# Narrow attention heads: keys read from their own 32 rows, four-step split of the maxima, powers moved by DMA

**Profile.** The page is one execution under the profiler, slowest core; times in us unless marked ns, Lnnn a source line. Parts: engine busy times, 40 slices in busy tenths (PEclk is TensorE's granted clock), DMA queues, the critical chain, the costliest instruction groups (busy, mean ns, idle before and its releaser), DMA issues. The chain is left out here.

```text
span 851.9 us, 19736 instructions; the slowest of 8 cores (845.1 to 851.9 us)
## 1 busy us (share of the span) xinstructions
PE 724.4 (85%) x7765; PEld 505.3 (59%) x7765; DVE 630.3 (74%) x1264; ACT 519.0 (61%) x1174; POOL 403.0 (47%) x431
## 2 busy tenths in 40 slices
PE   6878999899899989898988997698958777688873
PEld 4754676577557656665775576466747564244561
DVE  3559977996888799689959982355998539799455
ACT  3326876777677777767767864456835446266632
POOL 1507755673666467456736750506992255400000
PEclk9799999999999999999999998898987687599997
DMA  8311101050106013210501010303002010100000
GB/s 236 116 33 45 41 8 28 18 158 20 45 2 176 1 45 88 91 44 2 175 3 44 8 41 1 99 2 81 2 0 50 1 52 20 31 1 2 1 1 12
DMA packets 18604, 38.85 MB, mean 46 GB/s; under 512 B 6216, under 2 KB 12360, under 8 KB 16464
## 3 DMA queue, kind: packets, MB, share of 16 engines
q1 hardware_dynamic: 18512, 37.59, 15.7%
HBM read 24.21 MB, written 0.26 MB: 29 GB/s over the span
## 5 line engine op out<-in xcount | busy, mean ns | idle before, releaser
L1015 POOL TENSOR_TENSOR wb_work<-wb_work,wb_tab 128x256 f32<-128x256 f32 x192 | 158.6, 850 | 53.6 <-DVE wb_work L941 53.1
L762 PE MATMUL bank<-wb_w_qkv,wb_ysh 128*128 128x512 f32 x192 | 103.3, 621 | 5.2 <-DVE wb_ysh L1085 3.6
L1020 POOL TENSOR_TENSOR wb_work<-wb_work 128x512 f32<-128x512 f32 x48 | 63.3, 1320 | 73.3 <-DVE wb_work L949 72.4
L861 ACT ACTIVATE wb_work<-bank 128x512 f32<-128x512 f32 x96 | 56.9, 593 | 55.3 <-PE bank L762 54.7
L949 DVE TENSOR_TENSOR wb_work<-wb_work,wb_tab 128x512 f32<-128x512 f32 x96 | 81.5, 849 | 0.2
L1026 POOL TENSOR_TENSOR wb_pr<-wb_pr,wb_den 128x512 f32<-128x512 f32 x48 | 50.0, 1042 | 52.3 <-DVE wb_den L971 52.3
L768 PEld LDWEIGHTS bank<-ident,wb_work 128*128 128x128 f32 x384 | 44.6, 140 | 50.4 <-DVE wb_work L954 26.5
L935 DVE TENSOR_REDUCE wb_ss<-wb_work 128x8 f32<-128x512 f32 x96 | 65.2, 679 | 12.2 <-ACT wb_work L861 12.2
L941 DVE SCALAR_TENSOR_TENSOR wb_work<-wb_rn,bank 128x512 f32<-128x512 f32 x96 | 65.1, 678 | 10.4 <-ACT wb_rn L867 8.4
L768 PE MATMUL bank<-ident,wb_work 128*128 128x128 f32 x384 | 59.8, 278 | 9.2 <-DVE wb_work L954 9.2
L898 ACT ACTIVATE wb_pt<-bank 64x512 f32<-64x512 f32 x96 | 56.3, 587 | 6.3 <-PE bank L804 5.8
(11 more groups left out here) (477 smaller groups left out, 1799.5 us busy)
## 6 DMA issues: line engine op xcount, KB each, us to landing
wb_w_qkv<-in_L_ffn_Wqkv SPq DMA_DIRECT2D x6, 1536.0 KB, 8.5
wb_vs<-wb_v SPq DMA_DIRECT2D x12, 768.0 KB, 5.2
wb_w_o<-in_wb_wo SPq DMA_DIRECT2D x6, 512.0 KB, 9.4
wb_w<-in_L_ffn_W SPq DMA_DIRECT2D x6, 341.0 KB, 9.6
wb_vs<-wb_v SPq DMA_DIRECT2D x12, 128.0 KB, 5.8
wb_w<-in_wb_w SPq DMA_DIRECT2D x6, 192.0 KB, 9.7
sk_operands<-sk_PQ SPq DMA_DIRECT2D x2, 512.0 KB, 5.4
wb_scales<-in_wb_scales SPq DMA_DIRECT2D x6, 128.0 KB, 6.7
```

Source lines behind the costliest of these rows:

```text
L762: e.matmul(self.B[n % 2][:, :], self.ysh[:, 128 * t:128 * t + 128], w.w_qkv[:, l % 2, f:f + 512], start=True, stop=True).then_inc(self.qk. ...
L861: e.activation(self.sq[:, n % 2, :], self.B[n % 2][:, :], ACT.Square).then_inc(self.squared.sem, 1)
L1015: a = e.tensor_tensor(rb[:, :, o:o + 32], hat[:, :, s:s + 32], tab[:, l % 2, 2 * j + 1, t:t + 1, o:o + 32].to_broadcast([128, 8, 32]), ALU ...
L1020: e.tensor_tensor(ra, ra, rb, ALU.add).then_inc(self.rotated[0].sem, 1)
```

**Timings so far.**

- time, median of three runs: 854.35 us (853.9 to 854.97)
- time of the profiled execution: 853.69 us
- its span, slowest core: 851.9 us (845.1 to 851.9 us over the cores)
- busy: TensorE / VectorE / ScalarE / GpSimd: 724.4 / 630.3 / 519.0 / 403.0 us
- granted TensorE clock, mean of the slowest core: 0.925
- the narrow-heads stage: from about 675 to 812 us of the span
- the affine of the input (L2014), second sequence: 0.41 us

**Reference program.**

```python
def _L2_ffn_ref(x, ln_g, ln_b, wq, wk, wv, wo, gate_w, w1, b1, w2, b2):
    H = 32
    B, S, D = x.shape            # per core: 2 sequences, 256 tokens, D = 128
    hd = D // H                  # 4
    xn = (x - mu) / jnp.sqrt(var + 1e-05) * ln_g + ln_b
    q = (xn @ wq).reshape(B, S, H, hd)
    k = (xn @ wk).reshape(B, S, H, hd)
    v = (xn @ wv).reshape(B, S, H, hd)
    att = jnp.einsum('bqhd,bkhd->bhqk', q, k) / np.float32(np.sqrt(hd))
    p = jax.nn.softmax(att, axis=-1)
    o = jnp.einsum('bhqk,bkhd->bqhd', p, v).reshape(B, S, D) @ wo + x
    ...                          # experts: h = gelu(o @ w1 + b1), y = h @ w2 + b2
# state space kernel: K = 2 Re(sum_n Ct[h, n] exp(dtA[h, n] l)), l = 0 .. 255
```

**Modification.** Scores of every chunk are made from the 32 rows of queries and keys that belong to the head, so the padded copies, their memsets and their DMA are gone. The split of the maxima has four VectorE instructions in place of five: the second piece is written straight from the subtraction, beside the subtraction that gives the rest. The scaling of the last pieces of the second half of the heads goes from GpSimd to ScalarE; GpSimd adds them two chunks at a time. The powers are moved by four DMA in place of two DMA and two VectorE copies, issued in the stage before. All beats of the stage have new values.

```diff
--- before.py
+++ after.py
@@ -1732,10 +1732,11 @@
 
 
 NARROW_BEATS = {
-    "kernel": 0.85, "kernel_step": 0.12, "kernel_copy": 1.31, "lag": -0.88, "norm1": -17.64, "norm2": 3.26, "affine": -10.02, "values": 20.67,
-    "v": 31.89, "heads": 21.09, "head": 2.96, "max": 0.61, "split": 0.79, "rows": 1.89, "add": 2.01, "second": 3.53, "exp": 2.44, "av": 1.25,
-    "o_back": 3.7, "o_turn": 3.52, "o": 4.99, "end": 14.11, "ot": 5.51, "wo": -7.34, "h1": 3.78, "up": 2.23, "gelu": 9.02, "down": 3.6,
-    "x1": 5.29, "halves": 10.78, "half": 2.49, "keys": 1.55, "project": 0.39, "first": 1.58, "rest": 1.95, "pieces": 4.78, "late": -13.13,
+    "third": -15.51, "kernel": -1.33, "kernel_step": 0.41, "kernel_copy": 1.67, "lag": -0.86, "norm1": -0.84, "norm2": 3.03,
+    "affine": -49.06, "values": 34.51, "v": 35, "heads": 57.28, "head": 4.2, "max": 1.94, "split": 3.29, "rows": 2.52, "add": 4.65,
+    "second": 4.03, "exp": 14.95, "av": 1.05, "o_back": 17.86, "o_turn": 3.04, "o": 5.39, "end": 8.26, "ot": 21.98, "wo": 16.84,
+    "h1": 18.76, "up": 42.78, "gelu": 48.29, "down": 44.81, "x1": 45.66, "halves": 21.83, "half": 3.36, "keys": 1.91, "project": -9.28,
+    "first": 2.96, "rest": 0.26, "pieces": 2.87, "late": -36.28,
 }
 
 
@@ -1764,7 +1765,6 @@
         ident16 = sb("ident16", [128, 128], BF16)
         cleared = sem("cleared")
         CLEARED = 1 + 3 * SEQ
-        ALONE = 4 * 16
         b = NARROW_BEATS
         hs, chunks = range(H3), range(NC)
 
@@ -1780,11 +1780,7 @@
                 self.q16, self.k16 = sb("q16", [128, NC, T], BF16), sb("k16", [128, NC, T], BF16)
 
 
-                powers = (g.kernel.PQ, g.kernel.operands)[z][:, :, :, :].rearrange("p x a h -> p (x a h)").bitcast(BF16)
-                self.k_heads = powers[:, 0:(NC - 1) * 4 * T].rearrange("p (n j t) -> p n j t", j=4, t=T)
-                self.zeroed = done("zeroed")
-                self.k_alone = [g.semaphore(nc, c, f"nh_k_alone_{hf}_{z}") for hf in range(2)]
-                self.scaled = sb("scaled", [128, NC // 2, T], BF16)
+                self.scaled = sb("scaled", [128, 2, NC // 2, T], BF16)
 
                 self.v = sb("v", [128, CH, H3, ROWS])
                 self.nmx, self.unsplit = sb("nmx", [128, 2, CH, 4]), sb("rest", [128, 2, CH, 4])
@@ -1804,7 +1800,7 @@
                 self.first, self.rest_done, self.second, self.third = done("first", 4), done("rest_done", 4), done("second", 4), done("third", 2)
                 self.pieces = done("pieces_0", 2), done("pieces_1", 2)
                 self.score, self.max = done("score", H3), done("max", H3)
-                self.split, self.rows, self.added = done("split", 5 * NC), done("rows", NC), done("added", NC)
+                self.split, self.rows, self.added = done("split", 3 * NC), done("rows", NC), done("added", NC)
                 self.less, self.exp, self.av = done("less", H3), done("exp", H3), done("av", NC)
                 self.o_back, self.o_turn, self.r_den, self.o_done = done("o_back", NC), done("o_turn", NC), done("r_den", NC), done("o_done", NC)
 
@@ -1861,15 +1857,7 @@
             def operands(self, h):
 
                 r, ck = slice(32 * (h % 4), 32 * (h % 4) + 32), h // 4
-                return (self.q16[r, 0, :], self.k16[r, 0, :]) if ck == 0 else (self.q16[:, ck, :], self.k_heads[:, ck - 1, h % 4, :])
-
-            def keys_alone(self, e, hf):
-                e.wait_ge(*self.zeroed.of(0))
-                e.wait_ge(*self.pieces[hf].of(0, 1))
-                first, last = max(1, NC // 2 * hf), NC // 2 * (hf + 1)
-                for j in range(4):
-                    r = slice(32 * j, 32 * j + 32)
-                    e.dma_start(self.k_heads[r, first - 1:last - 1, j, :], self.k16[r, first:last, :]).then_inc(self.k_alone[hf], 16)
+                return self.q16[r, ck, :], self.k16[r, ck, :]
 
             def first_pass(self, e, h):
                 ck = h // 4
@@ -1885,8 +1873,6 @@
                     e.wait_ge(*self.max.of(0, h - 1))
                 else:
                     e.wait_ge(*self.added.of(0, ck - 1))
-                if ck in (1, NC // 2) and h % 4 == 0:
-                    e.wait_ge(self.k_alone[int(ck > 1)], ALONE)
                 q, k = self.operands(h)
                 for t in range(CH):
                     m = e.matmul(self.B[0][:, T * t:T * t + T], q[:, 128 * t:128 * t + 128], k, start=True, stop=True)
@@ -1895,7 +1881,7 @@
             def max_rows(self, e, ck):
 
                 yield self.head(4 * ck + 3) + b["rows"]
-                e.wait_ge(*self.split.of(0, 5 * ck + 4))
+                e.wait_ge(*self.split.of(0, 3 * ck + 2))
                 for t in range(CH):
                     m = e.matmul(self.B[0][:, 128 * t:128 * t + 128], self.max_cols[:, ck % 2, t, :, :].rearrange("p a b -> p (a b)"), ident16[:, :], start=True, stop=True)
                 m.then_inc(self.rows.sem, 1)
@@ -1970,6 +1956,10 @@
                 yield self.half(hf, x, "second")
                 e.wait_ge(*self.rest_done.of(0, 2 * hf + x))
                 e.activation(part, self.rest_of(hf, x), ACT.Copy).then_inc(self.second.sem, 1)
+                if hf:
+                    yield self.half(hf, x, "third")
+                    e.wait_ge(*self.second.of(0, 2 + x))
+                    e.activation(self.scaled[:, x, :, :], part, ACT.Copy, scale=later[:, 2 * x + 1:2 * x + 2]).then_inc(self.third.sem, 1)
 
             def exps(self, e, h):
                 ck, j = h // 4, h % 4
@@ -2031,13 +2021,11 @@
                 e.wait_ge(*self.second.of(0, 2 * hf + x))
                 part, column = self.part(hf, x), later[:, 2 * x + 1:2 * x + 2]
                 if hf:
-
-                    scaled = self.scaled[:, :, :]
-                    if x:
-                        e.wait_ge(*self.pieces[hf].of(0, 0))
-                    e.tensor_scalar(scaled, part, column, None, ALU.mult).then_inc(self.third.sem, 1)
                     e.wait_ge(*self.third.of(0, x))
-                    e.tensor_tensor(part, scaled, self.rest_of(hf, x), ALU.add).then_inc(self.pieces[hf].sem, 1)
+                    for n in range(0, NC // 2, 2):
+                        two = slice(n, n + 2)
+                        m = e.tensor_tensor(part[:, two, :], self.scaled[:, x, two, :], self.rest_of(hf, x)[:, two, :], ALU.add)
+                    m.then_inc(self.pieces[hf].sem, 1)
                 else:
                     e.scalar_tensor_tensor(part, part, column, self.rest_of(hf, x), ALU.mult, ALU.add).then_inc(self.pieces[hf].sem, 1)
 
@@ -2056,14 +2044,11 @@
                 if ck >= 2:
                     e.wait_ge(*self.rows.of(0, ck - 2))
                 e.tensor_copy(cols_[:, :, :, MAX_ROW], nmx).then_inc(self.split.sem, 1)
-                e.wait_ge(*self.split.of(0, 5 * ck))
+                e.wait_ge(*self.split.of(0, 3 * ck))
+                e.tensor_tensor(cols_[:, :, :, MAX_ROW + 1], nmx, cols_[:, :, :, MAX_ROW], ALU.subtract)
                 e.tensor_tensor(rest, nmx, cols_[:, :, :, MAX_ROW], ALU.subtract).then_inc(self.split.sem, 1)
-                e.wait_ge(*self.split.of(0, 5 * ck + 1))
-                e.tensor_copy(cols_[:, :, :, MAX_ROW + 1], rest).then_inc(self.split.sem, 1)
-                e.wait_ge(*self.split.of(0, 5 * ck + 2))
-                e.tensor_tensor(rest, rest, cols_[:, :, :, MAX_ROW + 1], ALU.subtract).then_inc(self.split.sem, 1)
-                e.wait_ge(*self.split.of(0, 5 * ck + 3))
-                e.tensor_copy(cols_[:, :, :, MAX_ROW + 2], rest).then_inc(self.split.sem, 1)
+                e.wait_ge(*self.split.of(0, 3 * ck + 1))
+                e.tensor_tensor(cols_[:, :, :, MAX_ROW + 2], rest, cols_[:, :, :, MAX_ROW + 1], ALU.subtract).then_inc(self.split.sem, 1)
                 yield self.head(4 * ck + 3) + b["add"]
                 e.wait_ge(*self.rows.of(0, ck))
                 e.tensor_tensor(self.q16[:, ck, :], self.q16[:, ck, :], self.B[0][:, 0:T], ALU.add).then_inc(self.added.sem, 1)
@@ -2109,9 +2094,6 @@
         def _(e):
             g.kernel.order(e)
             g.load_next(e)
-            for hf in range(2):
-                for s in streams:
-                    s.keys_alone(e, hf)
 
         @block.gpsimd
         def _(e):
@@ -2120,9 +2102,6 @@
                 e.memset(s.max_cols[:, :, :, :, :], 0.0).then_inc(cleared, 1)
                 e.memset(s.v[:, :, :, DH3:DH3 + 1], 1.0).then_inc(cleared, 1)
                 e.memset(s.v[:, :, :, DH3 + 1:ROWS], 0.0).then_inc(cleared, 1)
-            for s in streams:
-                g.kernel.past_powers(e, s.z)
-                e.memset(s.k_heads[:, :, :, :], 0.0).then_inc(s.zeroed.sem, 1)
             e.wait_ge(cleared, CLEARED)
             by_beat(s.last_pieces(e, 1, x) for s in streams for x in range(2))
 
@@ -2138,7 +2117,6 @@
 
         @block.vector
         def _(e):
-            g.kernel.keep_powers(e)
             by_beat(x for s in streams for x in s.on_vector(e))
             for s in streams:
                 e.wait_ge(*s.x1_done.of(0))
@@ -2164,7 +2142,6 @@
```

(26 more changed lines are left out.)

**Estimate beforehand.** In the narrow-heads stage VectorE was taken as the fuller engine, with TensorE at full clock; before it, projections waited for a stalled affine. 854.3 - 13 (savings) + 7 (lower clock) = 848 us, between 836 and 871 us.

**Effect.** Run time went down by 0.71%.

The kernel after takes 848.63 us, the median of four runs (847.63 to 848.80), against 854.55 us for four runs of the kernel before. The ratio is 0.9929, with a 95% interval of 0.9912 to 0.9946: 0.7% faster.

The account below looks back on a forecast made before the run.

Parts of the forecast that it names:

- The clock is low for about half of the stage, at about 1 us a chunk, 7 us in all: Narrow-heads stage: score products filling 32 rows instead of 128 lower TensorE's clock, costing 7 us over seven chunks.
- Heads in different rows run partly side by side, which softens it: Score products on TensorE: heads lying in different rows partly overlap, softening the low clock's cost; no separate size given.
- The affine beside the memset gives back 4.3 us: Before the projections: without the 6.06 us memsets on GpSimd, the 4.71 us VectorE affine gives back about 4.3 us.
- Stalls of VectorE beside GpSimd, about 4 us: Small VectorE steps stalled while GpSimd scales: these stalls mostly go once GpSimd no longer scales, saving about 4 us.
- One split step less, 3.4 us: Split of the maxima: one VectorE step of some 0.2 us per sequence leaves each chunk, 8 x 0.43 = 3.4 us.
- The copies of powers that VectorE no longer makes, 1.5 us in the sum: The two copies of powers leave VectorE, saving about 1.5 us.
- The strongest other outcome, 869 us: Clock at half through all heads, nothing overlapping: a chunk about 12.5 us, kernel about 869 us; chance of slower 0.41.

**Why the prediction was right, and by which sizes.**

The forecast of 848 us met 848.63 us, and the two opposing forces it named, work that goes away and a lower TensorE clock, are the ones that act. That the number fits so well is luck: the sum had 13 us of gain where the stage shows 18.3 us, and 7 us of loss where it shows 14.2 us, and the two errors cancelled.

- **The main cause.** The change takes work and waits away, and gives most of that back through TensorE's clock. Score products that read 32 rows instead of 128 let the granted clock fall from 1.00 (2.4 GHz) to 0.66 on average in the heads. Making the kernel after read 128 rows again, with its order of work untouched, took the ratio to the kernel before from 0.9929 to 0.9767, about 848.5 to 834.6 us. From the stage before (137.2 us) to that kernel (118.9 us) 18.3 us are won, 7.4 us ahead of the first split of the maxima, 10.4 us in the heads and 0.5 us behind; the 32 rows cost 14.2 of them, which leaves the 4.1 us by which the stage got shorter (133.1 us).
- **"The clock is low for about half of the stage, at about 1 us a chunk, 7 us in all": right in kind, half the size.** A mean granted clock of 0.66 in the heads between levels of 0.50 and 1.00 means that the low level had 68% of the time ((1.00 - 0.66) / 0.50). A settled chunk takes 10.25 us with 32 rows and 7.59 us with 128 in the same order, so 2.66 us a chunk, and 14.2 us in the stage. In the old order, reading 32 rows while the padded copies were still made took the kernel to a ratio of 1.0133, about 865.9 us, and the stage from 137.2 to 149.9 us.
- **"Heads in different rows run partly side by side, which softens it": right.** In the kernel after, a first product of one head and a second product of another start together, at the low clock (at 718.98 and 718.99 us) as at the full clock here:

```profile
760.39 0.09 PEld L1878 LDWEIGHTS bank<-nh_k,nh_q 32*128 32x128 bf16 x1 [0.27 <-DVE nh_nmx L2038]
760.40 0.28 PE L1878 MATMUL bank<-nh_k,nh_q 32*128 32x256 bf16 x1
760.40 0.09 PEld L1898 LDWEIGHTS bank<-nh_q,nh_k 32*128 32x128 bf16 x1
760.40 0.28 PE L1898 MATMUL bank<-nh_q,nh_k 32*128 32x256 bf16 x1
```

  What it is worth shows between the first chunk's split and the second's, where the clock is 0.50 whichever rows are read: 8.42 us with 32 rows, 10.97 us when the second chunk's products read 128. The Trainium skill (TensorE: Matmul & The Clock Gate, Why this matters for your kernels) advises to put products of small depth at different multiples of 32 rows, so that they run at the same time. The trace agrees that they can, with a start 0.01 us or less apart, and that it helps at the same clock; but the stage as a whole was slower by 14.2 us, because the clock went with the rows.
- **"The affine beside the memset gives back 4.3 us": right, and too small.** The affine (the VectorE step that scales the projections' input) went from 4.71 to 0.41 us. Taking away only the padded copies, their memsets and their DMA, in the old order and with 128 rows read, shortened the stage by 6.4 us, all of it before the first split. The projections began 4.35 us earlier, and the first took 3.72 us instead of 6.43 us: in the kernel before TensorE had stood idle for 5.39 us and then worked at the low clock (0.50; 5.22 to 6.43 us for that projection over the cores).
- **"Stalls of VectorE beside GpSimd, about 4 us": right in kind, the size open between 2 and 4 us.** Putting the scaling back on GpSimd alone brought steps of 0.98 to 1.14 us back into the first chunk's split. The distance to the next split grew by 3.0 us, the stage by 2.1 us, and the kernel took 852.1 us, 3.6 us more by the ratios.
- **"One split step less, 3.4 us": the step of the sum that failed.** It took a VectorE saving in every chunk as time, though VectorE would no longer be what a chunk waits for once the clock was low. With the fifth step put back into the kernel after, the settled chunk still takes 10.25 us; VectorE's wait for TensorE shrinks from 2.01 to 1.33 us instead. Of the seven distances from split to split only the first grows on all eight cores, by 0.7 us. (The step itself was taken too small: for both sequences the split lasts 1.96 us with it and 1.29 us without, 0.67 us where the sum had 0.43 us.)
- **What the prediction left out: the new order of work.** The change with the beats of before takes as long as the kernel before (ratio 0.9995, interval 0.997 to 1.002). The new order is worth 3.7 us in the stage. At the full clock it and the other savings in the heads show larger: the heads take 58.8 us there, against 69.5 us for the old kernel without its copies, and a chunk 7.59 instead of 8.48 us. How much of that is the order, how much the split and how much the scaling was not taken apart at the full clock.
- **The copies of powers that VectorE no longer makes, 1.5 us in the sum:** not tried alone, and nothing of it is seen. With the old order the first projection starts 15.47 us after the last residual sum ahead of the stage when DMA moves all the powers, and 15.44 us after it when VectorE copies its part and the padded copies are gone. VectorE had time for them.
- **The strongest other outcome, 869 us, did not come.** It needed the low clock throughout and no overlap. The clock comes back to 1.00 once in each chunk, for about 3.4 us, after the value products and transposes, which read 128 rows; and score products of different heads do overlap.

**What to carry to other kernels.**

Before narrowing matmuls to fewer rows because the rest are zeros, look at the granted clock where they stand: here a product of 32 rows took as long as one of 128 at the same clock, gained only where it overlapped with another, and the clock fell for all that ran beside it. Price the padding and its upkeep apart; here the upkeep (two memsets and the DMA) cost 6.4 us and the padding was worth 12.7 to 14.2 us, so zeros made without stalling a neighbour may be the better step, which was not tried. A saving on one engine counts only while that engine is what the next step waits for, and a change that lowers a clock can move that. A stall can cost more than its length: here 4.35 us of waiting were followed by a projection that took 2.71 us more at the low clock.

**What the runs showed of the hardware that was not expected.**

- With score products of 32 rows the granted clock in the settled chunks was 0.66 (new order, TensorE busy 9.2 to 9.5 of 10 us) and 0.67 (old order, 9.9). With products of 128 rows it was 1.00 (new order, 9.6 to 9.9; old order with padded keys, 8.3 to 8.9). Rows of zeros counted as rows: the padded kernel stood at 1.00.
- The fall comes in the middle of dense work. In the kernel after the clock was at 1.00 for about 3.4 us after 758.6 us, with score products, and fell at about 762 us; TensorE had been busy 0.65, 0.80 and 0.98 of the three microseconds before. With 32 rows in the old order it fell once a chunk too, with TensorE busy 9.85 of 10 us. The Trainium skill (TensorE: Matmul & The Clock Gate, What's actually happening) describes a clock of two levels set by how busy TensorE has been; the two levels are those of the trace, and busy time as the profile counts it does not tell the two cases here apart: the padded kernel was less busy (8.3 to 8.9 of 10 us) and kept the full clock.
- At the low clock a pair of 32-row products lasts 0.60 us, and a pair of 128 rows 0.61 us, padded or not: fewer rows save no time in the product itself. But sixteen pairs of 32 rows, of several heads, needed 0.38 us each from start to start, and pairs of 32 and of 128 rows that take turns 0.54 us each.
- After 5.39 us without work TensorE made sixteen projection products at a clock of 0.50 for most of them, in 6.43 us; without the idle time the same products took 3.72 us.
